# First cross-attention of a two-layer decoder: one matmul for mask and maxima, scores on 32 rows, q multiplied by a visibility flag

### Which function is being tuned?

```python
def _L0_xattn_ref(values, keys, query, mask, Wv, Wk, Wq, Wo, bo):
    NEG = -1e+20
    N, Sq, E = query.shape
    H = 16
    D = E // H
    v = (values @ Wv.T).reshape(N, -1, H, D)
    k = (keys @ Wk.T).reshape(N, -1, H, D)
    q = (query @ Wq.T).reshape(N, Sq, H, D)
    energy = jnp.einsum('nqhd,nkhd->hnqk', q, k)
    energy = jnp.where(mask == 0, NEG, energy)
    attn = jax.nn.softmax(energy / jnp.sqrt(jnp.float32(D)), axis=-1)
    out = jnp.einsum('hnqk,nkhd->nqhd', attn, v).reshape(N, Sq, E)
    return out @ Wo.T + bo
x = x + _L0_xattn_ref(ctx_1024, ctx_1024, _layernorm(x), mask, ...)
```

### What was edited?

The mask (77 rows, bfloat16) and the transposed negated maxima are now in one tile `mb`: rows 0 to 76 hold the mask, rows 96 to 99 the maxima of the four heads, the rest zeros. A constant with an identity in rows 0 to 76 and a one in row 96 + j adds both to a head's scores in one matmul. The score matmul itself reads the 32 rows of its head alone, where it read 128. A score step thus has two matmuls in place of three, mask first for even heads and scores first for odd ones. The copy of the transposed maxima writes 32 partitions where it wrote 128. Once, a matmul with ones sums the mask over the keys, VectorE turns the sum into a flag for each query (`anyk`: 1 where a key is visible), and the q projection of each batch is read from PSUM by VectorE, multiplied by the flag, where ScalarE copied it. Beside that: one more constant of 128 columns, one memset, and the mask made twice. The diff:

```diff
--- before.py
+++ after.py
@@ -34,6 +34,7 @@
 BROWS = 33
 BITS = [28 - 2 * i for i in range(15)]
 MROW = 24
+XROW = 96
 
 NST, NMX, NMI, NPT, NQS = 2, 3, 2, 8, 3
 
@@ -51,7 +52,7 @@
 CONSTS = ([("ident", P), ("cos", S), ("sin", S), ("onerow", 1), ("headmask", J), ("tri", P), ("pick", E)]
           + [(f"or{k}", 3) for k in BITS])
 CONSTS16 = [("id16", P), ("selqh", G * P), ("selql", G * P), ("selkh", G * P), ("selkl", G * P),
-            ("irep", J * C), ("selm0", J * C), ("selm1", H1 * C)]
+            ("irep", J * C), ("one16", P), ("selm0", J * C), ("selm1", H1 * C)]
 
 
 def offsets(cols):
@@ -167,7 +168,7 @@
         return out[:first_score], out[first_score:], tail
 
     def cross0_context():
-        return ([(("proj", CROSS0, 0, "k"), 1)] + [(("ks0", g), 1) for g in range(G)]
+        return ([(("any",), 1), (("proj", CROSS0, 0, "k"), 1)] + [(("ks0", g), 1) for g in range(G)]
                 + [(("v0", b), 1) for b in range(B)])
 
     def cross1_context():
@@ -414,7 +415,6 @@
         smscale = sb("smscale", [P, 1])
         gbias = sb("gbias", [P, E])
         maskT = sb("maskT", [C, S], I32)
-        maskb = sb("maskb", [C, S], BF16)
         stats = sb("stats", [P, QT, 6])
         mv = sb("mv", [P, QT, 2])
         veps = sb("veps", [P, QT])
@@ -429,7 +429,8 @@
         mneg = sb("mneg", [P, 2, QT, P], F16)
         mnegb = sb("mnegb", [P, 2, QT, P], BF16)
         mneg1 = sb("mneg1", [P, 2, QT, P], F16)
-        mtb = sb("mtb", [P, 2, S], BF16)
+        mb = sb("mb", [P, 2, S], BF16)
+        anyk = sb("anyk", [P, S])
         mt1 = sb("mt1", [P, S], F16)
         va = sb("va", [P, 2, QT, H, 32])
         va1 = sb("va1", [P, 2, QT, 32])
@@ -714,6 +715,7 @@
                         eng.memset(vy[:, :, :, DH:DH + 1].rearrange("p b h o -> p (b h) o"), 1.0)\
                            .then_inc(sem("v_ones"), 1)
                         eng.memset(mnegb[:], 0.0).then_inc(sem("mneg_cleared"), 1)
+                        eng.memset(mb[:], 0.0).then_inc(sem("mb_cleared"), 1)
                         eng.memset(mneg1[:], 0.0).then_inc(sem("mneg_cleared"), 1)
                         eng.memset(gT[:], 0.0).then_inc(sem("gT_set"), 1)
                         pool.wait_ge(sem("gT_set"), 1)
@@ -786,6 +788,8 @@
                     qk, m = int(which == "k"), B * C if (ph, which) == (CROSS0, "k") else S
                     if ph == SELF0:
                         act.wait_ge(sem("cf_ready"), done(*key))
+                    elif (ph, which) == (CROSS0, "q"):
+                        act.wait_ge(sem("cross_cf_ready"), b + 1)
                     else:
                         helper_filled(act, hb)
                         if nth[key]:
@@ -831,7 +835,7 @@
                     copy(qs[:, slot_of[ph, n], :], mi[:, hb % NMI, :]).then_inc(read_sem(hb), 1)
                 elif kind == "mT" and args[0] == CROSS0:
                     helper_filled(act, hb)
-                    copy(mtb[:, args[1] % 2, :], mi[:, hb % NMI, :]).then_inc(read_sem(hb), 1)
+                    copy(mb[XROW:P, args[1] % 2, :], mi[XROW:P, hb % NMI, :]).then_inc(read_sem(hb), 1)
                 elif kind == "ymT":
                     helper_filled(act, hb)
                     copy(mt1[:], mi[:, hb % NMI, :]).then_inc(read_sem(hb), 1)
@@ -976,6 +980,11 @@
                     for t in range(QT):
                         last = three(o[:, t * m:(t + 1) * m], xh[:, b, tile(t)], xl[:, b, tile(t)], w(WV[ph]), w(WV[ph], 1))
                     last.then_inc(sem("helper_filled"), 1)
+                elif kind == "any":
+                    once("mask_ready", 1)
+                    once("const16_loaded", 16)
+                    helper_free(hb)
+                    mm(o, c16("one16")[0:C, :], mb[0:C, 0, :], start=True, stop=True).then_inc(sem("helper_filled"), 1)
                 elif kind == "v0":
                     b, = args
                     helper_free(hb)
@@ -1006,7 +1015,7 @@
                         once("mask_ready", 1)
                         mx_free(u)
                         mm(mx[:, u % NMX, 0:J * C], lhs, kx[:, b, g].rearrange("p j c -> p (j c)"), start=True, stop=False)
-                        mm(mx[:, u % NMX, 0:J * C], maskb[:, tile(qt)], c16("irep")[0:C, :], start=False, stop=True)\
+                        mm(mx[:, u % NMX, 0:J * C], mb[0:C, 0, tile(qt)], c16("irep")[0:C, :], start=False, stop=True)\
                             .then_inc(sem("mx_filled"), 1)
                     else:
                         helper_read(pe, helper_of[("ks", ph, ks_owner(ph, n))])
@@ -1032,10 +1041,19 @@
                     if ph == CROSS0:
                         out = st[0:C, u % NST, :]
 
-                        mm(out, kx[:, b, g, j, :], qs[:, slot_of[ph, n], :], start=True, stop=False)
-                        mm(out, c16("id16")[0:C, 0:C], maskb[:], start=False, stop=False)
-                        mm(out, c16("selm0")[:, j * C:(j + 1) * C], mtb[:, n % 2, :], start=False, stop=True)\
-                            .then_inc(sem("st_filled"), 1)
+                        r = slice(32 * j, 32 * j + 32)
+
+                        def scores(start):
+
+                            return mm(out, kx[r, b, g, j, :], qs[r, slot_of[ph, n], :], start=start, stop=not start)
+
+                        def masked(start):
+
+                            return mm(out, c16("selm0")[:, j * C:(j + 1) * C], mb[:, n % 2, :], start=start, stop=not start)
+
+                        first, second = (scores, masked) if j % 2 else (masked, scores)
+                        first(True)
+                        second(False).then_inc(sem("st_filled"), 1)
                     else:
                         r = slice(32 * j, 32 * j + 32)
                         mm(st[:, u % NST, :], ks[r, ks_slot[ph, n], tile(kt)], qs[r, slot_of[ph, n], :], start=True, stop=True)\
@@ -1298,13 +1316,24 @@
                     if nth[key]:
                         dve.wait_ge(sem("cl_ready"), nth[key])
                     eng.tensor_tensor(cf[:], rope[:, 0], rope[:, 1], ALU.add).then_inc(sem("cf_ready"), 1)
+                elif kind == "any":
+                    helper_filled(dve, hb)
+                    eng.tensor_scalar(anyk[:], o, (C - 0.5) * NEG, None, ALU.is_gt).then_inc(read_sem(hb), 1)
+                elif kind == "proj" and args[0:3:2] == (CROSS0, "q"):
+                    ph, b, which = args
+                    helper_filled(dve, hb)
+                    helper_read(dve, helper_of["any",])
+                    dve.wait_ge(sem("cl_ready"), nth[key])
+                    eng.tensor_tensor(cf[:], o, anyk[:], ALU.mult).then_inc(read_sem(hb), 1)
+                    helper_read(dve, hb)
+                    dve.sem_inc(sem("cross_cf_ready"), 1)
                 elif kind == "max":
                     ph, n, qt, j = args
                     u = at[key]["mx"]
                     dve.wait_ge(sem("mx_filled"), u + 1)
                     dve.wait_ge(sem("mneg_cleared"), 3 if ph == CROSS0 else 1)
                     if ph == CROSS0:
-                        eng.tensor_reduce(mnegb[:, n % 2, qt, MROW::32],
+                        eng.tensor_reduce(mnegb[:, n % 2, qt, XROW:XROW + J],
                                           mx[:, u % NMX, 0:J * C].rearrange("p (j c) -> p j c", j=J),
                                           AX.X, ALU.max, negate=True).then_inc(sem("mx_read"), 1)
                     else:
@@ -1492,7 +1521,10 @@
                 if key == ("mT", SELF0, 9):
 
                     dve.wait_ge(sem("small_loaded"), 16 * 7)
-                    eng.tensor_scalar(maskb[:], maskT[:], 0.0, NEG, ALU.is_equal, ALU.mult).then_inc(sem("mask_ready"), 1)
+                    dve.wait_ge(sem("mb_cleared"), 1)
+                    for k in range(2):
+                        last = eng.tensor_scalar(mb[0:C, k, :], maskT[:], 0.0, NEG, ALU.is_equal, ALU.mult)
+                    last.then_inc(sem("mask_ready"), 1)
 
 
 def constants():
@@ -1534,9 +1566,11 @@
                         s[DK * (J * g + j) + k, g, 32 * j + DK * t + k] = 1
         put16(name, s)
     put16("irep", np.tile(np.eye(C), (1, J)))
+    put16("one16", np.ones((P, P)))
     m0 = np.zeros((P, J, C))
     for j in range(J):
-        m0[32 * j + MROW, j] = 1
+        m0[0:C, j] = np.eye(C)
+        m0[XROW + j, j] = 1
     put16("selm0", m0)
     m1 = np.zeros((P, H1, C))
     for h in range(H1):
```

### What did one profiled run look like?

One profiled execution on the slowest core, in us unless ns is written; L12 is line 12 of the kernel. 1 busy time (PEld: TensorE's weight loads), 2 busy tenths in 40 slices (PEclk: granted clock), 3 DMA queues, 4 the chain that ended last, 5 costly groups with the idle time before them and its releaser, 6 DMA issues.

```text
span 1253.4 us, 25305 instructions
## 1 busy us (share of the span) xinstructions
PE 1098.9 (88%) x8955; PEld 587.8 (47%) x8955; DVE 859.0 (69%) x1946; ACT 817.3 (65%) x1439; POOL 325.3 (26%) x306
## 2 busy tenths in 40 slices
PE   5987888988999678999987989898789987899998
PEld 1222222223455355777744222222247765677776
DVE  4879897873444477876668787878465646766665
ACT  2575666776666656788853777776744436678886
POOL 3104010020010454456532000000000004356663
PEclk8787997998999999999998998989999999999999
DMA  4100000000000000001000000000000000000001
GB/s 131 65 1 1 1 10 8 2 1 1 1 2 1 18 19 18 18 19 28 26 1 18 1 1 1 1 1 1 2 1 2 1 9 9 19 26 27 27 10 35
DMA packets 11245, 17.68 MB, mean 14 GB/s; under 512 B 1286, under 2 KB 5671, under 8 KB 10996
## 3 DMA queue, kind: packets, MB, share of 16 engines
q1 hardware_dynamic: 11124, 16.05, 4.2%
HBM read 15.00 MB, written 1.05 MB: 13 GB/s over the span
## 4 chain that ended last, share of the span: by engine, by line
PE 61%; DVE 8%; ACT 7%; issue 6%; POOL 2%; DVEq 0%; ACTq 0%; POOLq 0%
PE pv L1065 7%; PE mx L942 5%; PE mx L944 5%; PE mx L943 5%; PE st L942 4%; PE st L943 4%; PE st L944 4%; PE st L1041 4%; PE mx L1015 3%; ACT pt L851 3%; PE mi L1072 2%; DVE xn L1275 2%; PE pv L1062 1%; PE mi L942 1%; PE st L1035 1%
## 5 line engine op out<-in xcount | busy, mean ns | idle before, releaser
L851 ACT ACTIVATE pt<-st 128x512 f32<-128x512 f32 (+1 forms) x608 | 337.4, 596 | 157.9 <-PE st L1041 91.5
L1312 DVE TENSOR_REDUCE mneg<-mx 128x1 f16<-128x512 f32 x512 | 324.5, 685 | 55.1 <-PE mx L1015 53.7
L897 ACT ACTIVATE pt<-st,b 128x512 f32<-128x512 f32 x288 | 197.6, 687 | 105.8 <-PE st L944 91.5
L1041 PE MATMUL st<-qs,ks 32*128 32x512 f16 x512 | 161.6, 401 | 51.4 <-ACT pt L851 39.0
L697 POOL TENSOR_TENSOR rstd<-veps,minus_half 128x4 f32<-128x4 f32 x24 | 24.2, 1008 | 545.6 <-DVE veps L1266 545.6
L615 POOL TENSOR_TENSOR cross<-pt,cross 128x512 f16<-128x512 f32 x102 | 121.8, 1197 | 140.8 <-ACT cross L771 100.4
L1015 PE MATMUL mx<-ks,qs 32*128 32x512 f16 x512 | 148.5, 409 | 6.7 <-DVE mneg L1312 6.4
L1065 PE MATMUL pv<-pt,va 128*32 128x512 f32 x1024 | 151.2, 665 | 2.3 <-ACT pt L851 2.3
L942 PE MATMUL mx<-w2h,cross 128*128 128x128 f16 x768 | 140.5, 221 | 1.6 <-POOL cross L615 1.0
L944 PE MATMUL mx<-w2h,cross 128*128 128x128 f16 x768 | 140.4, 221 | 0.0
L943 PE MATMUL mx<-w2l,cross 128*128 128x128 f16 x768 | 140.4, 221 | 0.0
(11 more groups left out here) (208 smaller groups left out, 2092.2 us busy)
## 6 DMA issues: line engine op xcount, KB each, us to landing
w1f<-in_w SPq DMA_DIRECT2D x18, 256.0 KB, 2.6
w2f<-in_w SPq DMA_DIRECT2D x18, 256.0 KB, 2.6
wf<-in_pack SPq DMA_DIRECT2D x1, 1416.0 KB, 6.2
x<-in_x SPq DMA_DIRECT2D x4, 256.0 KB, 7.1
out_x<-x SPq DMA_DIRECT2D x4, 256.0 KB, 2.3
const<-in_const SPq DMA_DIRECT2D x1, 852.0 KB, 6.4
const<-in_const SPq DMA_DIRECT2D x1, 669.0 KB, 4.4
wf<-in_pack SPq DMA_DIRECT2D x1, 350.0 KB, 5.8
```

Source lines behind the costliest of these rows:

```text
L851: eng.activation(pt[0:rows, t % NPT, :], st[0:rows, u % NST, :], ACT.Exp, scale=scale)\
L897: eng.activation(hid[:, unit % 2, ft, :], st[:, u % NST, :], ACT.Gelu_apprx_tanh, bias=b1[:, int(ph == FFN1), e, ft:ft + 1]).then_inc(sem( ...
L1041: mm(st[:, u % NST, :], ks[r, ks_slot[ph, n], tile(kt)], qs[r, slot_of[ph, n], :], start=True, stop=True)\
L1312: eng.tensor_reduce(mneg[:, n % 2, qt, r:r + 1], mx[:, u % NMX, :], AX.X, ALU.max, negate=True)\
```

### How long did it take before?

| | |
|---|---|
| median of 3 runs | 1265.92 us (1259.52 to 1266.88) |
| profiled execution, its own time | 1255.23 us |
| span of the profiled execution | 1253.4 us |
| mean granted clock | 0.946 of full speed |
| first cross-attention, score steps | 304 to 411 us of the span |
| busy over the whole span | PE 88%, DVE 69%, ACT 65%, POOL 26% |
| chain that ended last, whole span | PE 61%, DVE 8%, ACT 7%, issue 6%, POOL 2% |
| chain within 304 to 411 us | L1035 12.1%, L1036 11.6%, L1037 11.6%, L1062 13.0%, L1008 7.6%, L1009 6.5% |

### Did it help?

Slower: a run takes 1.1% more time than it did.

| kernel | median | ratio to the kernel before |
|---|---|---|
| before | 1263.79 us (8 runs, 1259.16 to 1266.96) | 1 |
| changed | 1277.46 us (8 runs, 1268.74 to 1283.85) | 1.0107, 95% interval 1.0074 to 1.014 |

The change makes the kernel slower by 1.07%, 13.7 us. The profiled execution of the changed kernel took 1276.84 us, with a span of 1275.0 us. Medians are over all runs of a kernel; ratios and their intervals are worked out from its fast runs alone (those within 1.5% of its fastest), so a ratio is not always the quotient of the two medians beside it.

What follows compares the result with a forecast made beforehand. TensorE was taken to bound the first cross-attention. Savings of 14.1 + 1.5 less costs of 3, 1 and 0.5 gave 11.1 us, so 1265.9 - 11.1 = 1254.8 us, stated as 1255; range 1247 to 1263 us.

Steps and rivals of the forecast that it cites:

- TensorE is the limit in this stage: In the first cross-attention TensorE is busy 100.7 of 107 us, against 69.9 us for ScalarE and 51.3 us for VectorE.
- 64 x 0.22 = 14.1 us come off TensorE, 3 us of it go back into waits: One of three matmuls leaves each of 64 score steps, 14.1 us saved; 3 us return as TensorE waits with two score banks.
- Rows of 32 do not shorten a matmul but let it start beside another, 1 to 2 us gained: Score matmuls: only head 3's, beside the 77-row mask matmul of the max step, and the last few steps gain, 1 to 2 us.
- The q projection on VectorE: 1 us in all: VectorE reads it in 0.69 us against ScalarE's 0.6, plus hop and queue; three chains inside the stage cost 1 us.
- the flag, the memset and the second mask under 1 us: These lie in the self-attention and cost under 1 us, entered in the sum as 0.5 us.
- The way to the other side: 32-row matmuls and new gaps lower the stage's clock from 1.00, stretching TensorE's 100 us by a fifth: about 1275 us; slower by over 1%: 0.04.

### Why was the prediction wrong?

The prediction was 1255 us and a likely gain of 9 to 11 us; the kernel became 13.7 us slower. What the runs show of each step:

- **The main cause.** The change is slower for two reasons of about equal size, and together they outweigh the matmul it saves. Reading only 32 rows in the score matmul costs 8 to 13 us: added alone to the kernel before, it made the kernel 12.8 us slower (1277.36 us, ratio 1.0107, 1.0071 to 1.0143), and taken back alone from the changed kernel it gave 1268.99 us in place of 1277.46 us. The flag on q (a matmul with ones, and a detour of the q projection over VectorE) costs 8 to 11 us: added alone it made the kernel 9.2 us slower (1273.99 us, ratio 1.0064, 1.0035 to 1.0093), and without it the kernel with full rows fell from 1268.99 to 1260.88 us (ratio to the kernel before 1.0033, then 0.9943). The merged matmul alone gives 0.57% back (ratio 0.9943, 0.9913 to 0.9972; 7 us by the ratio, 3.9 us by the medians 1264.75 and 1260.88 us). In ratios: -0.57% + 0.64% + 1.07% = +1.14%, where the whole change measured +1.07%; each term is uncertain by 0.3% to 0.4%, and by the medians the three give about 18 us where 13.7 us were measured, so that the sum comes out so close is in part luck.
- **"TensorE is the limit in this stage"** was right. With one matmul of three taken out, and only the mask on the scores lost, the kernel took 1254.52 us where the kernel before took 1266.05 us (ratio 0.994, 0.99 to 0.9981).
- **"64 x 0.22 = 14.1 us come off TensorE, 3 us of it go back into waits"** was too high. With the merged matmul alone 15 units took 92.5 us where they had taken 100.3 us: 7.8 us off for the 13.2 us of 60 matmuls, so 5.4 us went back. A unit without a projection gained 0.74 us of 0.88 us; one with a projection gained 0.53 us, as TensorE's two waits at the batch boundary grew together from 1.28 to 1.50 us.
- **"Rows of 32 do not shorten a matmul but let it start beside another, 1 to 2 us gained"** is the first step that failed: the term of 1.5 us gained was a loss of 8 to 13 us. It was read from two 32-row matmuls of the self-attention that start together, with other 32-row matmuls beside them. Here each stands between matmuls of full height. Around each change of height the weights are loaded only when their own matmul starts (0.11 us for those of the 32-row one), where they are otherwise loaded while the matmul ahead runs: starts are 0.31 and 0.33 us apart in place of 0.22 us. That is 0.2 us for each of 64 steps, 13 us, and at full clock a unit of the changed kernel took 5.96 us against 5.86 us with three matmuls. With 64 rows the distances were the same. The Trainium skill has this in the page TensorEngine Tiling (Array Packing), section Key Properties: "Changing tiling mode (not just tile) drains the TensorE". By that rule nearly every step here pays twice, once into the small mode and once out of it, and the traces agree: 0.09 us going in, 0.11 us coming out. The page gives no size. Nor did the matmul start beside the 77-row mask matmul of a max step, as the prediction had it for head 3: it starts 0.23 us behind it (368.18 and 368.41 us), where a full-height one starts 0.14 us behind.
- **"The q projection on VectorE: 1 us in all", "the flag, the memset and the second mask under 1 us"** is the second step that failed: with the flag the kernel lost 8 to 11 us. The read itself was priced well (684 ns). The chain from projection to use grew by only 0.54 us (2.96 to 3.50 us), but the growth fell in a place where TensorE already idled. The idle time at the boundary went from 0.53 to 1.14 us, and the granted clock fell from 1.00 to 0.50 at two of the three such waits in the changed kernel: for 10.2 us, starting 1.2 us after a 1.35 us wait, and for 13.7 us right at the end of the third wait, of 1.14 us. The first of these falls may be chance: nine other profiles had a wait of 0.97 to 1.58 us at that place and no fall. Profiles of five kernels without the flag show no fall at the two later boundaries; of five with it four do. Between the first and the last unit's copy the flag added 4.7 us to the kernel before, 7.0 us to the one with full rows and the merged matmul, and 12.3 us to the one with 32 rows (one profile each). The length of one wait alone does not decide it: the second wait of the changed kernel, 1.14 us too, had no fall behind it, and with the merged matmul alone a wait of 1.28 us at the same boundary, with a short one of 0.22 us behind it, had none either.
- **The rest of the flag's price** lies ahead of that stretch, at the end of the self-attention. The last but one unit there took 22.4 us in place of 15.6 us in four of five profiles with the flag, 16 us of it at half clock. But 13 of these 16 us come before TensorE's wait of 2.42 us for the first q projection, behind a wait of 0.6 us for keys of the context, so the detour does not explain them, and a kernel without the flag had a long fall there once as well. That the flag costs this much is shown; how it does so is shown by these profiles only in part.
- **The way to the other side**, "32-row matmuls and new gaps let the clock fall, 1275 us", had the time nearly right and half of the reason. The clock did fall, to 0.89 in the stage, at the gaps that the flag's detour makes longer. The 32 rows cost their 12.8 us without it: with them alone the stage ran at a clock of 1.00 and was 11.8 us longer (112.1 us in place of 100.3 us).
- **What stays open.** Removing the flag from the changed kernel with its 32 rows gave 1275.34 us in four runs that spread from 1267.35 to 1281.24 us, so its price there is not settled. Why the clock falls at the end of the self-attention is open, and so is what the one matmul with ones has to do with it. The merged matmul with neither the 32 rows nor the flag had a median clock of 0.931, little above the 0.929 with the flag alone and below the 0.934 of the kernel before, so the flag is not all that bears on the clock. And the clock over the whole program varies from run to run by what happens outside the stage (the stretch behind it took 840 to 855 us in the profiles), which no experiment took apart.

### What carries over to other kernels?

Before a matmul is cut to fewer rows, look at its neighbours: among full-height matmuls the cut saved nothing here and cost about 0.2 us each time. Read a small operation by the chain it lies in, and by whether the limiting engine already idles there: a flag priced at 1.5 us cost 9, and 0.54 us on a 2.96 us chain doubled a wait of TensorE, beside which the clock then fell in four of five profiles. When a change has three parts, price each alone; the good one here, merging the mask and the maxima, was worth 0.57% and was hidden under the other two.

### What did the runs show of the hardware?

- A matmul on 32 or on 64 rows between matmuls of full height (77 rows count as full) starts 0.31 us after the one ahead and holds back the next by 0.33 us, where full-height ones of 512 columns start every 0.22 us. Its weight load of 0.11 us begins with it, and so does the next one's.
- In an otherwise full stream at a clock of 1.00, where TensorE waited twice close together (0.66 to 1.28 us, and 1.13 to 1.38 us some 2 us later), the clock went to 0.50 for 3.4 to 13.7 us in 7 of 10 cases, starting within the second wait or within 0.2 us of its end. With 0.22 to 0.85 us in place of the second wait it stayed at 1.00 in 10 of 10. All are the two later batch boundaries of the ten profiles.
- The granted clock did not follow the amount of work: with a third of the stage's score matmuls taken out it was 0.939 over the runs, beside 0.936 for the kernel before, and with 14 us (64 x 0.22) of redundant matmuls added to the kernel with flag and full rows it was 0.929, beside 0.926.
